# AdaLN plus mixture of experts: one low part made ahead of the runs, block 2 turned a unit sooner, the lane squares in four parts

### What is the reference?

```python
# modulate: scale by the condition, project, normalise
ys = y * scale
d = jax.lax.rsqrt(jnp.einsum('bi,io->bo', ys * ys, weight * weight) + EPS)
out = jnp.einsum('bsi,io->bso', Efou * ys[:, None, :], weight) * d[:, None, :]
# experts, on flat = out as 2048 x 128
out = _swiglu(flat, shared_gate, shared_up, shared_down)
logits = flat @ router_w.T
probs = jax.nn.softmax(logits, axis=-1)
top_vals, top_idx = jax.lax.top_k(probs, TOP_K)              # TOP_K = 2 of 7
top_vals = top_vals / (top_vals.sum(-1, keepdims=True) + 1e-09)
...
for e in range(E_ROUTED):
    eo = _swiglu(flat, routed_gate[e], routed_up[e], routed_down[e])
    routed = routed + combine[:, e:e + 1] * eo
# and last: x + out + routed
```

### What was edited?

Three things move, and no arithmetic changes. VectorE's `low_rows(1)` (block 1's low part) is issued before `find_runs` instead of behind it. The transposes of block 2, their rounding and its low part come with unit S6 and no longer with S7; in TensorE's order this puts the transposes ahead of `sum_codes`, and in VectorE's order it puts the low part behind `tile_experts` and ahead of unit S7's multiply. `lane_hots` makes its 4096 columns in four operations of 8 groups and no longer in two of 16, each of which counts the semaphore up, and `sum_codes` waits at every eighth group.

```diff
+        CODE_PART = GROUPS // 4
         COUNT_AFTER, CODES_AFTER, STAGE_AFTER, SLOTS_AFTER = 2, 6, 7, 8
-        TURN_AFTER = {("S", 1): 1, ("S", 7): 2, ("P", MIDDLE): 3}
-        SPLIT_AFTER = {("S", 2): 1, ("S", 7): 2, ("P", MIDDLE): 3}
+        TURN_AFTER = {("S", 1): 1, ("S", 6): 2, ("P", MIDDLE): 3}
+        SPLIT_AFTER = {("S", 2): 1, ("S", 6): 2, ("P", MIDDLE): 3}
...
             def sum_codes():
                 for g in range(GROUPS):
-                    if g % TILES == 0:
-                        pe.wait_ge(codes_ready, g // TILES + 1)
+                    if g % CODE_PART == 0:
+                        pe.wait_ge(codes_ready, g // CODE_PART + 1)
                     mm = nc.tensor.matmul(p_code, at_lane[:, :, g], pair_code[:, :, g],
                                           start=g == 0, stop=g == GROUPS - 1)
...
             def lane_hots():
                 dve.wait_ge(lane_ready, 2)
-                for g in (slice(0, TILES), slice(TILES, GROUPS)):
+                for first in range(0, GROUPS, CODE_PART):
+                    g = slice(first, first + CODE_PART)
                     nc.vector.tensor_tensor(at_lane[:, :, g], lane[:, :, g],
-                                            slot_lane[:, g].unsqueeze(1).to_broadcast([P, P, TILES]),
+                                            slot_lane[:, g].unsqueeze(1).to_broadcast([P, P, CODE_PART]),
                                             ALU.is_equal).then_inc(codes_ready, 1)
...
                 if (kind, n) == ("S", 2):
+                    low_rows(SPLIT_AFTER[kind, n])
                     in_front = find_runs()
...
-                if (kind, n) in SPLIT_AFTER:
+                if (kind, n) in SPLIT_AFTER and (kind, n) != ("S", 2):
                     low_rows(SPLIT_AFTER[kind, n])
```

### What did one profiled run look like?

The page is one execution under the profiler, slowest core; times in us unless marked ns, Lnnn a source line. Parts: engine busy times, 40 slices in busy tenths (PEclk is TensorE's granted clock), DMA queues, the critical chain, the costliest instruction groups (busy, mean ns, idle before and its releaser), DMA issues.

```text
span 161.7 us, 3443 instructions
## 1 busy us (share of the span) xinstructions
PE 151.1 (93%) x1162; PEld 141.8 (88%) x1162; DVE 109.6 (68%) x288; ACT 91.6 (57%) x157; POOL 84.6 (52%) x107
## 2 busy tenths in 40 slices
PE   7999989898999999999999999999999999999940
PEld 7988877887899989999999999999999999998830
DVE  4659799866766967766667676757667665145793
ACT  7386712025566666566666666566667763425690
POOL 7910000057720777777777777777777772650000
PEclk9999999879999999999999999999999999999995
DMA  4999999501110111111112211211121310116964
GB/s 114 300 380 323 400 357 303 201 16 49 49 32 6 34 49 55 49 49 49 53 49 49 58 58 40 62 42 60 38 62 43 59 49 32 37 49 183 281 191 130
DMA packets 14337, 17.93 MB, mean 111 GB/s; under 512 B 1712, under 2 KB 10032, under 8 KB 14320
## 3 DMA queue, kind: packets, MB, share of 16 engines
q1 hardware_dynamic: 11888, 12.72, 24.5%
q0 software_dynamic: 2432, 4.99, 11.2%
HBM read 13.11 MB, written 4.59 MB: 109 GB/s over the span
## 4 chain that ended last, share of the span: by engine, by line
PE 78%; DVE 6%; DMA 5%; POOL 4%; issue 3%; ACT 2%; SPq 1%; DVEq 0%; POOLq 0%
PE p_y L627 18%; PE p_gate L521 7%; PE p_gate L523 6%; PE p_gate L522 6%; PE p_up L521 6%; PE p_up L523 6%; PE p_up L522 6%; PE p_s L610 5%; DMA pair_in<-pair_rows 3%; PE p_y L637 3%; PE p_x L578 3%; PE p_x L516 2%; DMA pair_rows<-y_row,dst_row 1%; DVE acc L1065 1%; PE p_h L590 1%
## 5 line engine op out<-in xcount | busy, mean ns | idle before, releaser
L435 POOL DMA_INDIRECT slot_in<-mod_rows,src_row x38 | 39.2, 1030 | 36.5 <-DVE dst_row L1019 25.2
L737 ACT ACTIVATE silu<-p_gate 128x512 f32<-128x512 f32 x54 | 32.3, 598 | 42.9 <-PE p_gate L523 40.1
L1027 DVE TENSOR_TENSOR hidden<-silu,p_up 128x512 f32<-128x512 f32 x54 | 36.9, 684 | 24.5 <-PE p_up L523 14.3
L442 POOL DMA_INDIRECT pair_rows<-y_row,dst_row x38 | 38.0, 1000 | 22.1 <-ACT y_row L750 10.8
L1041 DVE TENSOR_TENSOR staged<-raw,staged 128x256 fp32r<-128x256 f32 x88 | 31.7, 421 | 15.7 <-ACT staged L730 15.6
L627 PE MATMUL p_y<-wt_down,hidden 128*128 x256 | 31.2, 275 | 0.0
L627 PEld LDWEIGHTS p_y<-wt_down,hidden 128*128 128x128 f32 x256 | 29.9, 192 | 0.1
L730 ACT ACTIVATE staged<-raw 128x1024 fp32r x22 | 23.3, 1057 | 1.9 <-issue 0.8
L521 PE MATMUL p_gate<-xt_hi,staged 128*128 128x256 f32 x64 | 19.4, 302 | 0.6
L523 PE MATMUL p_up<-xt_lo,staged 128*128 128x256 f32 x64 | 18.1, 283 | 0.0
L522 PE MATMUL p_up<-xt_hi,staged 128*128 128x256 f32 x64 | 18.1, 283 | 0.0
(11 more groups left out here) (197 smaller groups left out, 247.6 us busy)
## 6 DMA issues: line engine op xcount, KB each, us to landing
raw<-weights SPq DMA_DIRECT2D x8, 512.0 KB, 8.1
pair_in<-pair_rows SPq DMA_DIRECT2D x8, 256.0 KB, 5.6
wt_down<-weights SPq DMA_DIRECT2D x1, 1792.0 KB, 16.1
x_sb<-x_t SPq DMA_DIRECT2D x4, 256.0 KB, 5.2
mod_rows<-rows SPq DMA_DIRECT2D x2, 512.0 KB, 10.9
out<-acc SPq DMA_DIRECT2D x3, 256.0 KB, 2.7
slot_in<-mod_rows,src_row POOLq DMA_INDIRECT x38, 2.7
pair_rows<-y_row,dst_row POOLq DMA_INDIRECT x38, 2.3
```

Of the source, the lines that this page charges most:

```text
L435: nc.gpsimd.indirect_dma_start(slot_in[:, j % SLOT_RING, :], None, mod_rows[:, :], bass.IndirectOffsetOnAxis(src_row[:, m:m + 1], 0)).then ...
L442: nc.gpsimd.indirect_dma_start(pair_rows[:, :], bass.IndirectOffsetOnAxis(dst_row[:, m:m + 1], 0), y_row[:, r % Y_RING * 2 + n, :], None). ...
L737: nc.scalar.activation(silu[:, h % 2, :], p_gate[h % 2][:, :], ACT.Silu).then_inc(silu_ready, 1)
L1027: nc.vector.tensor_tensor(hidden[:, h % HIDDEN_RING, :], silu[:, h % 2, :], p_up[h % 2][:, :], ALU.mult)\
```

### What were the times without the change?

| what | value |
|---|---|
| median of 3 runs | 163.03 us (161.98 to 166.43) |
| the profiled execution, its own time | 163.47 us |
| its span in the profile | 161.7 us |
| mean granted clock of TensorE | 0.977 |
| TensorE busy (matmul) | 151.1 us, 93% |
| VectorE busy | 109.6 us, 68% |
| ScalarE busy | 91.6 us, 57% |
| GpSimd busy | 84.6 us, 52% |
| chain that ended last | PE 78%, DVE 6%, DMA 5%, POOL 4%, issue 3% |

### What did the forecast say?

TensorE was taken to bound the kernel; 0.7 (sums) + 0.43 (transposes) + 0.52 (wait before S8) is 1.65, with about 0.15 us of weight loading 1.8, so 163.0 becomes 161.2 us, range 159.6 to 162.8.

### Faster or slower?

The changed kernel took 161.22 us (median of 6 executions, 160.68 to 161.57), the kernel before 163.25 us (median of 6, the three of the first measurement among them). The profiled execution took 161.35 us, with a span of 159.6 us and a mean granted clock of 0.987 (before: 161.7 us and 0.977).

The account below looks back on a forecast made before the run.

Parts of the forecast that it names:

- The sum behind it: Whole kernel: 0.7 + 0.43 + 0.52 us plus about 0.15 us of hidden weight loading, 1.8 us off 163.0.
- TensorE bounds the kernel, and what it saves early moves the whole end: TensorE, busy 49.75 of 50 us from 50 to 100: savings before routed items at 42.7 us move the end.
- Block 1's low part ahead of the runs buys nothing alone: At S4: the 0.63 us wait goes, but TensorE waits longer for squares still beginning near 27.6 us.
- The premise that VectorE works without a gap up to the squares: VectorE before the squares: no idle gap, so reordering two operations leaves the squares' start near 27.6 us.
- The squares in quarters let the sums end 0.7 us sooner: Code sums: begin near 28.3, not 28.94, and end about 0.7 us sooner than at 31.70.
- The feared slowness of shorter runs: Squares over 8 groups might take 1.2 us each; with a longer low clock, 164.5 us; slower overall: chance 0.03.
- The transposes and the wait ahead of S8 bring 0.43 + 0.52 us: TensorE: 0.43 us of transposes move into the wait before the squares; the 0.52 us wait before S8 goes.
- I expect the drop to stay: Behind the code sums: granted clock stays at 0.50; its shortening, up to 1.5 us more, was only added upside.

Follow-up runs that it names:

- The third part of the change alone: Kernel before with only block 2's transposes, rounding and low part moved from S7 to S6: 162.36 us against 163.51, ratio 0.9959.

### Why was the prediction right in its time, and where its sum holds?

It gave 161.2 us and the kernel took 161.22, within the range. The sum behind it had 1.8 us of saved work and a clock that stays as it was. Where the clock falls in both kernels, the traces show just that saving. But mostly the changed kernel kept its clock, and then the saved work is half of it and the clock brings the rest. So that the time was met to 0.02 us is luck.

**The main cause.** The change took about 1.8 us off the time (163.03 to 161.22 us, ratio 0.989). The kernel is faster because TensorE waits less, and fills its waits better, ahead of the routed items. From the start of the first unit to the first routed projection this is worth 0.92 us when TensorE keeps its clock behind the code sums (29.59, an estimate, to 28.67), and 1.79 us when the granted clock falls there from 1.00 to 0.50 in both kernels (31.10 to 29.31, by one profile of each). Between executions of like mean clock the whole kernel gains about 1.3 us, by few executions. The second source is that this fall seems to come in fewer executions: a mean clock of 0.983 or less stands in 30 of 47 before and in 2 of 16 after. With a wider limit of 0.985 and every execution counted it is 38 of 54 and 5 of 18, so that the size of this shift is uncertain. Where the clock falls, the eight down matmuls and the projection behind the sums take 3.87 us and not 2.36 in the kernel before, and the fall costs it 1.51 us. The changed kernel's same work took 3.78 us with a fall, but only 0.64 us of it reached the routed items (29.31 against 28.67), as the slow TensorE no longer had to wait for VectorE ahead of S8 and waited less at the last down product.

**"TensorE bounds the kernel, and what it saves early moves the whole end"** was right: from the first routed projection on the kernels take 119.03 us before and 118.99 after. Other profiles of the two kernels and their variants have 118.4 to 119.1, so this holds to some 0.7 us.

**"Block 1's low part ahead of the runs buys nothing alone"** was right within what the time can show: alone it gave a ratio of 0.998 (0.994 to 1.002). TensorE started S4 without its 0.63 us wait and waited 0.54 us instead at the next down product, for VectorE's addition of the shared sum. The premise that VectorE works without a gap up to the squares was a little off: the low part filled a short wait for the expert counts, so that the squares started 0.22 us sooner behind S0, and in the profile of that run the routed items started about 0.2 us sooner.

**"The squares in quarters let the sums end 0.7 us sooner"** was nearly met by the three parts together, and not by the quarters alone. With the whole change the sums ended 0.61 us sooner (counted from S0), of which 0.24 us is that the squares themselves started sooner. With the quarters alone it was 0.46 us (the next down product 19.49 us behind S0 and not 19.95). A quarter was taken for 0.6 us and took 0.683, since the halves took 1.216: the two sizes give 0.52 ns a column and a fixed 0.15 us for each operation. The Trainium skill, in "VectorE: DVE Perf Modes", section on the TRN2 errata, puts the measured fixed term of a 2048-element bf16 copy on VectorE at about 150 cycles, and these two sizes agree with it (0.15 us at its 0.96 GHz is 144 cycles). The feared slowness of shorter runs did not come. The fixed cost did no harm, because the sums need about 2.6 us themselves and with the changed kernel began only when S6 and the transposes were done.

**"The transposes and the wait ahead of S8 bring 0.43 + 0.52 us"** holds for a TensorE slowed behind the sums, for which it had been reckoned: with the fall, S8 started without a wait. At full clock only part of it came. The transposes brought 0.43 us, as they now fill time in which TensorE waited. Of the 0.52 us wait, 0.28 was left: TensorE was done with its work at 34.69 us, ahead of the low part, which VectorE ended at 34.91.

**What the sum left out** at full clock: 0.37 us was given back between S8 and the first routed projection. VectorE and ScalarE did not get faster, so the down product ahead of the routed items waited 0.45 us for the addition of the shared sum, where it had waited 0.24. The third part of the change alone had this same wait (0.44). So the sum of saved work is 0.61 + 0.43 + 0.25 - 0.37 = 0.92 us in the trace and not 1.8. With the fall nothing is given back there (5.26 us from S8 to the first routed projection against 5.27), and the sum is 0.63 us up to the end of the sums and 1.15 us from there to S8, together 1.8.

**"I expect the drop to stay"** was the step that failed. It rested on one profile, in which the clock fell, and took the fall for fixed. The fall is a matter of chance from execution to execution, and the profiled execution of the changed kernel was without it. The Trainium skill, in "TensorE: Matmul & The Clock Gate", Part 1, calls the throttled stretch at a kernel's start run-variable, as the activity is watched in step with nothing in the kernel; the runs here show a fall in mid-kernel that varies from execution to execution as well, but not whether for that reason. In the profiles the 1.51 us of the clock more than made up for the 0.9 us by which the sum is too high at full clock (2.43 us gained in all). The median gained less, as the kernel before keeps its clock in a part of its executions.

**What keeps the clock up** is only partly known. Filling the idle time ahead of the sums with nine small matmuls did not: 5 of 9 executions still lost that much clock, and the time stayed (ratio 0.9993). Six 512-column matmuls, half of them among the sums, did: 1 of 10, against 10 of 19 of the kernel before measured with it, and the time stayed level in spite of the added work. So what TensorE does just ahead of the sums of 38 columns and among them bears on the fall; wide matmuls only ahead or only among them were not tried. Each part of the change alone had 3 of 8 to 5 of 10, which so few executions cannot tell from the 30 of 47 of before. Whether the three together make the fall rare, and why, is not settled. That the sums now follow without a pause, where TensorE had idled 0.65 us, does not explain it: the nine small matmuls and the quarters alone took that pause away too, and the clock still fell in 5 of 9 and 3 of 8 executions. The combinations of two parts were not tried.

### What carries over to other kernels?

When a profile shows a granted clock that falls once, look at the mean clock of every execution before it is put into a sum: it may be a matter of odds, and then the forecast needs both cases, each with its own sum, and a guess of how often each comes. Here the same change was worth 1.8 us at the one and 0.9 us at the other. A wait that is removed upstream of a chain that another engine sets comes up again at the next point where the two meet; reckon the new start of the waiting engine against the other engine's unchanged schedule, at the faster clock as well. Work that has to be done anyway is best moved into a wait that stays.

### What did the runs show of the hardware?

TensorE's clock fell to its lower level (1.2 GHz, a granted clock of 0.50) although the engine's busy share was 1.00 from 29 to 32 us; in the changed kernel's profile with a fall it was 1.00 from 29 us on, and the clock fell between 34 and 35. What TensorE did before it fell was 32 matmuls of 38 columns, one every 81 ns (2.58 us from the first to the work behind them), with a weight load for each. In the same place three 512-column matmuls between the halves of these sums, and three ahead of them, left the clock at 1.00 (2.4 GHz) in the profile. The fall costs 1.51 us where TensorE alone sets the pace, and cost 0.64 us where VectorE's work set part of it.
